# Four mixing layers over 16 images: another order of projections, scores and transposes in each pipeline step

### What is the reference?

```python
def _gn(v, G=32, eps=1e-05):                      # group norm, per image, 4 channels a group
    ...
    return ((g - m) / jnp.sqrt(s + eps)).reshape(v.shape)

def _L0_conv_ref(x, w_qkv, w_out, b_out):         # linear attention, 8 heads of 16
    qkv = x @ w_qkv
    ...
    k = jax.nn.softmax(k, axis=-1)                # over the 256 pixels
    context = jnp.einsum('bhdn,bhen->bhde', k, v)
    out = jnp.einsum('bhde,bhdn->bhen', context, q)
    ...
    return out @ w_out + b_out                    # with the two sides of the image swapped

def _L1_conv_ref(x, qkv_w, qkv_b, bias_table):    # windows of 8x8 pixels, 16 heads of 8
    ...
    attn = jnp.einsum('wihd,wjhd->whij', q, k)
    bias = bias_table[REL_IDX].transpose(2, 0, 1)
    attn = attn.reshape(n, NW, N_HEAD, WS, WS) + bias[None, None] + MASK[None, :, None]
    attn = jax.nn.softmax(attn, axis=-1).reshape(n * NW, N_HEAD, WS, WS)
    out = jnp.einsum('whij,wjhd->wihd', attn, v).reshape(n * NW, WS, c)
    ...

# x is 16 x 16 x 16 x 128, float32
x = x + _L0_conv_ref(_gn(x), L0_conv_w_qkv, L0_conv_w_out, L0_conv_b_out)
x = x + _L1_conv_ref(_gn(x), L1_conv_qkv_w, L1_conv_qkv_b, L1_conv_bias_table)
x = x + _L2_conv_ref(_gn(x), L2_conv_kernel, L2_conv_bias)   # 3x3, 8 groups, bias, relu
x = x + _L3_conv_ref(_gn(x), L3_conv_W)                      # 3x3, 32 groups
```

### What was edited?

The output projection of the window attention (`op`) and the y product of linear attention (`yp`) go ahead of the first half of the exact scores (`sb0`), which become the last work of the step on TensorE; VectorE then adds `x2` ahead of `x1`, and ScalarE squares x1 and x3 ahead of the exponentials of the first half. The v product (`v1p`) goes to bank 6, where q and k lay, in place of bank 5, and runs with the context product ahead of the transpose of the maxima. ScalarE takes the moments of the next input image after the copies of k and v, and the copy to `ctx_wo` after that of v; VectorE scales the context ahead of the copy of the transposed maxima. In the closing steps the transpose comes ahead of the values, its DMA ahead of the loads for the second convolution, and the last image has both halves of its scores and exponentials in one step (17).

```diff
--- before.py
+++ after.py
@@ -215,9 +215,9 @@
         k0_psum, v0_psum = bank4[:, 0:PIX], bank4[:, PIX:PIX + 2 * C]
         ctx_psum, m_psum, g_psum = bank4[:, 0:C], bank4[:, C:2 * C], bank4[:, 2 * C:3 * C]
         norm_psum = bank4[:, 3 * C:3 * C + 2 * 4]
-        ket_psum, y_psum, v1_psum = bank5[:, 0:2 * C], bank5[:, 0:PIX], bank5[:, 2 * C:4 * C]
+        ket_psum, y_psum = bank5[:, 0:2 * C], bank5[:, 0:PIX]
         maxt_psum = bank5[:].bitcast(F16)[0:MAXIMA, 0:2 * WS]
-        q_psum, k_psum, out_psum = bank6[:, 0:PIX], bank6[:, PIX:2 * PIX], bank6[:, 0:PIX]
+        q_psum, k_psum, out_psum, v1_psum = bank6[:, 0:PIX], bank6[:, PIX:2 * PIX], bank6[:, 0:PIX], bank6[:, 0:2 * C]
         c2_psum, c3_psum = bank7[:, 0:PIX], bank7[:, PIX:2 * PIX]
         window_table = [table_scaled[:].rearrange("p h i -> p (h i)"), p[:, 0, :], p[:, 1, :], bias_f32[:]]
 
@@ -233,6 +233,10 @@
             def tail(self):
 
                 return self.t >= IMAGES
+
+            def closing(self, stage):
+
+                return self.image(stage) == IMAGES - 1
 
             def first(self, stage):
 
@@ -331,11 +335,16 @@
                     sp.wait_ge(s_pad[2], 16 * st.this(CV2))
                     wait(sp, ev["c2p"], st.last(CV2))
                     load_shifts(2, stack2, pad2_dram)
+                if st.on(WSM) and st.tail():
+                    buf = st.image(WSM) % 2
+                    sp.wait_ge(ev["maxt"], st.this(WSM))
+                    row = q_spread[STACK:STACK + 1, buf].rearrange("p g w r i -> p (g w r i)")
+                    sp.dma_start(row.rearrange("p (a c) -> p a c", a=MAXIMA), max_t[:]).then_inc(s_maxrow, 16)
                 if st.on(PD3):
                     sp.wait_ge(s_pad[3], 16 * st.this(PD3))
                     wait(sp, ev["c3p"], st.last(PD3))
                     load_shifts(3, stack3, pad3_dram)
-                if st.on(WSM):
+                if st.on(WSM) and not st.tail():
                     buf = st.image(WSM) % 2
                     sp.wait_ge(ev["maxt"], st.this(WSM))
                     row = q_spread[STACK:STACK + 1, buf].rearrange("p g w r i -> p (g w r i)")
@@ -419,6 +428,21 @@
                     mm = pe.matmul(dst, p_lo[:, wx, sl], vh, start=False, stop=True)
                 return mm
 
+            def row_transpose(st):
+
+                pe.wait_ge(ev["max1"], st.this(WSM))
+                if st.on(LIN):
+                    pe.wait_ge(ev["ktok"], st.this(LIN))
+                else:
+                    pe.wait_ge(ev["x1"], st.last(LIN))
+                pe.transpose(maxt_psum, neg_max[:], ident16[:]).then_inc(ev["maxtp"], 1)
+
+            def first_conv(st):
+
+                pe.wait_ge(s_stack[2], 16 * TAP * st.this(CV2))
+                wait(pe, ev["outs"], st.t - CV3 + 1)
+                conv(c2_psum, conv2_w, stack2).then_inc(ev["c2p"], 1)
+
             def step(st):
                 if st.norms():
                     for i, stage in NORMS:
@@ -428,15 +452,11 @@
                     wait(pe, ev["ls"], st.last(LIN))
                     pe.matmul(norm_psum, c_("group_avg"), moments[:].rearrange("p s m -> p (s m)"),
                               start=True, stop=True).then_inc(batch_ev["gp"], 1)
-                if st.on(WPV) and st.tail():
-                    pe.wait_ge(ev["max1"], st.this(WPV))
-                    scores(1, st.image(WPV) % 2).then_inc(ev["sb1"], 1)
                 if st.on(CV3):
                     pe.wait_ge(s_stack[3], 16 * TAP * st.this(CV3))
                     wait(pe, ev["x3"], st.last(CV2))
                     conv(c3_psum, conv3_w, stack3).then_inc(ev["c3p"], 1)
-                if st.on(WPV) and not st.tail():
-                    pe.wait_ge(ev["max1"], st.this(WPV))
+                if st.on(WPV) and not st.closing(WPV):
                     scores(1, st.image(WPV) % 2).then_inc(ev["sb1"], 1)
                 if st.on(LIN):
                     pe.wait_ge(gn_ev[0]["xn"], st.this(LIN))
@@ -449,7 +469,7 @@
                     if st.first(WQK):
                         pe.wait_ge(s_w, 16 * 4)
                     pe.wait_ge(gn_ev[1]["xn"], st.this(WQK))
-                    wait(pe, ev["qklo"], st.last(WQK))
+                    wait(pe, ev["vlo"], st.last(WQK))
                     wait(pe, ev["x2"], st.last(WPV))
                     pe.matmul(q_psum, win_w[:, 0:C], xn1[:], start=True, stop=True)
                     pe.matmul(k_psum, win_w[:, C:2 * C], xn1[:], start=True, stop=True).then_inc(ev["qkp"], 1)
@@ -473,6 +493,8 @@
                     for ch in range(2):
                         mm = pe.transpose(ket_psum[:, ch * C:(ch + 1) * C], k_exp[:, ch * C:(ch + 1) * C], c_("ident"))
                     mm.then_inc(ev["ket"], 1)
+                if st.on(WSM) and st.tail():
+                    row_transpose(st)
                 if st.on(WPV):
                     pe.wait_ge(ev["vlo"], st.this(WPV))
                     pe.wait_ge(ev["plo0"], st.this(WPV))
@@ -481,61 +503,48 @@
                     values(0, st.image(WPV) % 2)
                     pe.wait_ge(ev["plo1"], st.this(WPV))
                     values(1, st.image(WPV) % 2).then_inc(ev["pv"], 1)
-                if st.on(WSM):
-                    pe.wait_ge(ev["max1"], st.this(WSM))
-                    if st.on(LIN):
-                        pe.wait_ge(ev["ktok"], st.this(LIN))
-                    else:
-                        pe.wait_ge(ev["x1"], st.last(LIN))
-                        pe.wait_ge(ev["vlo"], st.last(WQK))
-                    pe.transpose(maxt_psum, neg_max[:], ident16[:]).then_inc(ev["maxtp"], 1)
                 if st.on(LIN):
                     pe.wait_ge(ev["vtok"], st.this(LIN))
                     for ch in range(2):
                         mm = pe.matmul(ctx_psum, v_tok[:, ch, :], k_tok[:, ch, :], start=(ch == 0), stop=(ch == 1))
                     mm.then_inc(ev["ctxp"], 1)
-                if st.on(LIN):
-                    pe.wait_ge(ev["ctxs"], st.this(LIN))
-                    pe.matmul(m_psum, ctx_t[:], lin_wo[:], start=True, stop=True).then_inc(ev["mp"], 1)
                 if st.on(WQK):
-                    if st.on(LIN):
-                        pe.wait_ge(ev["ktok"], st.this(LIN))
-                    if st.on(WSM):
-                        pe.wait_ge(ev["maxt"], st.this(WSM))
+                    pe.wait_ge(ev["qklo"], st.this(WQK))
                     for wx in range(2):
                         mm = pe.matmul(v1_psum[:, wx * C:(wx + 1) * C], xn1[:, wx * C:(wx + 1) * C], win_w[:, 2 * C:3 * C],
                                        start=True, stop=True)
                     mm.then_inc(ev["v1p"], 1)
+                if st.on(WSM) and not st.tail():
+                    row_transpose(st)
+                if st.on(LIN):
+                    pe.wait_ge(ev["ctxs"], st.this(LIN))
+                    pe.matmul(m_psum, ctx_t[:], lin_wo[:], start=True, stop=True).then_inc(ev["mp"], 1)
                 if st.on(CV2) and not st.tail():
-                    pe.wait_ge(s_stack[2], 16 * TAP * st.this(CV2))
-                    wait(pe, ev["outs"], st.t - CV3 + 1)
-                    conv(c2_psum, conv2_w, stack2).then_inc(ev["c2p"], 1)
+                    first_conv(st)
                 if st.on(LIN):
                     pe.wait_ge(ev["ms"], st.this(LIN))
                     pe.matmul(g_psum, lin_wq_t[:], ctx_wo[:], start=True, stop=True).then_inc(ev["lp"], 1)
-                if st.on(WSM):
-                    pe.wait_ge(s_maxrow, 16 * st.this(WSM))
-                    if st.on(WPV):
-                        pe.wait_ge(ev["attn"], st.this(WPV))
-                    scores(0, buf).then_inc(ev["sb0"], 1)
-                if st.on(LIN):
-                    pe.wait_ge(ev["ls"], st.this(LIN))
-                    if st.on(WQK):
-                        pe.wait_ge(ev["vlo"], st.this(WQK))
-                    pe.matmul(y_psum, lin_all[:], xn0[:], start=True, stop=True).then_inc(ev["yp"], 1)
                 if st.on(WPV):
                     pe.wait_ge(ev["attn"], st.this(WPV))
                     if st.on(WQK):
-                        pe.wait_ge(ev["qklo"], st.this(WQK))
+                        pe.wait_ge(ev["vlo"], st.this(WQK))
                     for w in range(NW):
                         mm = pe.matmul(rows(out_psum)[:, w % 2 * WIN:(w % 2 + 1) * WIN, w // 2 * WIN:(w // 2 + 1) * WIN],
                                        attn[:, w // 2, w % 2].rearrange("p h q d -> p (h q d)"),
                                        c_("twice_ident"), start=True, stop=True)
                     mm.then_inc(ev["op"], 1)
                 if st.on(CV2) and st.tail():
-                    pe.wait_ge(s_stack[2], 16 * TAP * st.this(CV2))
-                    wait(pe, ev["outs"], st.t - CV3 + 1)
-                    conv(c2_psum, conv2_w, stack2).then_inc(ev["c2p"], 1)
+                    first_conv(st)
+                if st.on(LIN):
+                    pe.wait_ge(ev["ls"], st.this(LIN))
+                    if st.on(WSM):
```

(67 more changed lines are left out.)

### What did one profiled run look like?

How to read it: one execution, slowest core, us unless ns; L and a number is a source line. 1 busy time by engine, 2 the same in 40 slices (tenths; PEclk the granted TensorE clock), 3 DMA queues, 4 the chain that set the end, 5 groups by cost and what they waited for, 6 DMA issues and landing times.

```text
span 368.2 us, 9076 instructions
## 1 busy us (share of the span) xinstructions
PE 269.1 (73%) x3546; PEld 194.9 (53%) x3546; DVE 175.4 (48%) x494; ACT 150.9 (41%) x358; POOL 104.7 (28%) x66
## 2 busy tenths in 40 slices
PE   1456667788788798889898887988897785647243
PEld 0334546576666575757666665757574544324011
DVE  4234343636466565656565665656564515113110
ACT  2544335444445455464736454554545130220000
POOL 2951105050505051414234150504141414050010
PEclk9999688969899999999999999999999758586766
DMA  5913223344656766566666767657766745132502
GB/s 138 276 70 81 56 59 81 89 120 90 164 102 166 172 169 155 161 153 169 163 157 146 159 180 159 168 135 186 155 173 145 171 100 135 27 101 58 158 32 68
DMA packets 57469, 48.33 MB, mean 131 GB/s; under 512 B 22100, under 2 KB 50644, under 8 KB 57300
## 3 DMA queue, kind: packets, MB, share of 16 engines
q1 hardware_dynamic: 57428, 47.77, 52.9%
HBM read 35.49 MB, written 12.12 MB: 129 GB/s over the span
## 4 chain that ended last, share of the span: by engine, by line
PE 42%; DVE 11%; issue 11%; ACT 7%; DMA 4%; POOL 2%; SPq 1%; DVEq 0%; POOLq 0%; ACTq 0%
PE bank L377 15%; DVE neg_max L600 4%; ACT p L710 3%; PE bank L386 3%; ACT p_hi L711 3%; PE bank L443 2%; PE bank L392 2%; PE bank L495 2%; DVE xn L576 2%; POOL p_lo L824 2%; PE bank L407 2%; PE bank L404 2%; DMA stack<-xn_scratch 2%; PE bank L429 2%; PE bank L445 2%
## 5 line engine op out<-in xcount | busy, mean ns | idle before, releaser
L831 POOL TENSOR_TENSOR rstd<-var_eps,minus_half 128x4 f32<-128x4 f32 x21 | 21.2, 1008 | 216.8 <-DVE var_eps L567 213.8
L824 POOL TENSOR_TENSOR p_lo<-p,p_hi 128x1024 f16<-128x1024 f32 x32 | 67.4, 2126 | 30.6 <-DVE xn L576 30.6
L377 PE MATMUL bank<-stack,conv_w 128*32 128x256 f32 x768 | 56.5, 434 | 14.5 <-DMA stack<-xn_scratch 14.5
L600 DVE TENSOR_REDUCE neg_max<-bank 128x16 f16<-128x1024 f32 x32 | 38.9, 1219 | 26.4 <-PE bank L407 26.4
L710 ACT ACTIVATE p<-bank 128x1024 f32<-128x1024 f32 x32 | 32.8, 1023 | 41.3 <-PE bank L392 41.1
L377 PEld LDWEIGHTS bank<-stack,conv_w 128*32 128x32 f32 x768 | 23.7, 121 | 33.8 <-DMA stack<-xn_scratch 15.8
L404 PE MATMUL bank<-k_stack,q_spread 96*128 96x64 f16 x512 | 36.1, 196 | 0.0
L407 PE MATMUL bank<-mirror,bias 128*128 128x64 f16 x512 | 36.0, 196 | 0.0
L407 PEld LDWEIGHTS bank<-mirror,bias 128*128 128x128 f16 x512 | 34.6, 100 | 2.2 <-issue 0.8
L404 PEld LDWEIGHTS bank<-k_stack,q_spread 96*128 96x128 f16 x512 | 35.1, 100 | 1.0 <-issue 0.4
L715 ACT ACTIVATE squared<-x_all 128x256 f32<-128x256 f32 x48 | 19.8, 411 | 33.3 <-DVE x_all L694 31.0
(11 more groups left out here) (92 smaller groups left out, 517.9 us busy)
## 6 DMA issues: line engine op xcount, KB each, us to landing
stack<-xn_scratch SPq DMA_DIRECT2D x96, 161.0 KB, 3.4
q_spread<-q_scratch SPq DMA_DIRECT2D x48, 256.0 KB, 4.2
xn_scratch<-xn SPq DMA_DIRECT2D x32, 162.0 KB, 2.2
k_stack<-k_scratch SPq DMA_DIRECT2D x48, 64.0 KB, 1.9
k_scratch<-k_split SPq DMA_DIRECT2D x16, 128.0 KB, 2.1
q_scratch<-q_split SPq DMA_DIRECT2D x16, 128.0 KB, 2.8
out_ct<-out_sb SPq DMA_DIRECT2D x16, 128.0 KB, 1.8
x_all<-in_x SPq DMA_DIRECT2D x1, 1024.0 KB, 13.0
```

What stands on the lines that cost most here:

```text
L377: mm = pe.matmul(dst[QC * g:QC * (g + 1)], weights[:, dy, g, :], stack[:, g, dy:dy + SIDE, 0:SIDE], start=(dy == 0), stop=(dy == TAP - 1))
L600: dve.tensor_reduce(neg_max[:, cut], s_b[c][:].rearrange("p (a j) -> p a j", j=WS), AX_X, ALU.max, negate=True).then_inc(ev[f"max{c}"], 1)
L824: pool.tensor_tensor(p_lo[:, wx, :], p[:, wx, :], p_hi[:, wx, :], ALU.subtract).then_inc(ev[f"plo{wx}"], 1)
```

### How fast was the old version?

| | us |
|---|---|
| device time, median of 3 runs (lowest to highest) | 366.88 (366.8 to 367.89) |
| profiled execution, its own time | 370.05 |
| span of its profile | 368.2 |
| TensorE busy (matmul) | 269.1 (73%) |
| VectorE busy | 175.4 (48%) |
| ScalarE busy | 150.9 (41%) |
| GpSimd busy | 104.7 (28%) |
| TensorE share of the chain of waits | 42% |

### Did it help?

The edit saved 5.8% of the run time.

The kernel went from 366.84 us (median of 4 runs, 366.23 to 367.89) to 345.68 us (4 runs, 343.64 to 348.1). The ratio is 0.9423, 95% interval [0.9349, 0.9497]: 21.2 us faster, where 24 us were forecast. Executions more than 1.5% above the fastest of the same kernel are left out of all ratios here, but not out of the medians.

A forecast was written before the change was run, and what follows sets the result against it. The prediction took one chain through TensorE, with short waits for the other engines, to bound the steady steps. It summed 18 us from some 12 full steps and 6 us from the closing steps to 24 us: 343 us, range 334 to 354.

The forecast's parts named there:

- a clock that the forecast took as unchanged: Whole kernel: nothing is removed, so the clock and the DMA traffic per image were to stay as they were.
- 0.9 of the 1.21 us come back, 0.3 stays: End of a step: TensorE's 1.21 us idle shrinks by about 0.9; 0.3 stays, output projection waiting for low v.
- The v and context products fill the middle, 0.6 us a step: Middle of a step: these products fill TensorE's waits of 0.30 and 0.38 us, about 0.6 us of it real.
- 1.5 us a step over 12 steps, 18 us: Full steps: end and middle savings together give 1.5 us a step, 18 us over some 12 full steps.
- A cap by the loads of q: Guard scores of a shorter step: q copies must land before them though issued later; may cap the gain, unpriced.
- The closing steps give 6 us: Steps 16 to 18: row of maxima leaves the chain, 5.7 us, plus about 1 us, less some; counted 6 us.
- The strongest case for slower: Later exponentials delay second pair, guard scores and maxima by over 1.21 us: 0.4 us a step net, about 372; slower 0.04.

### Why was the prediction right, and where it was not?

The forecast was 343 us (334 to 354) and the kernel took 345.68 us, 366.84 us before. What was to be gained in a steady step, and why, was right; that the sum came so close is partly luck. The steady steps (6 to 15, in which all stages of the pipeline run) gave far less than the forecast had for a step, and the steps ahead of them more, in part by a clock that the forecast took as unchanged.

**Main cause.** TensorE no longer idles at the end of each step. Before, ScalarE did two exponentials of 1.02 us each before it squared x1, and the averaging matmul that opens the next step waited 1.21 us for that square. VectorE's squares of x2, which it needs too, ended within 0.1 us of it, as the output projection stood behind the scores. The change brings both forward, and no run took them apart. With the scores put last alone (and the additions and squares ordered to suit), the time fell to 0.9693 of the kernel before, about half of the 5.8% of the whole change, and steady steps that nothing else disturbed took 15.8 instead of 16.94 us. In the changed kernel the same wait was 0.19 us. In the traces the whole change gained 8.89 us up to step 6, 8.26 us in steps 6 to 15 and 4.75 us from step 16 on; the scores last alone gained 8.47 and 6.27 us in the first two stretches, and nothing in the third.

**"0.9 of the 1.21 us come back, 0.3 stays": direction right, size low.** The wait fell by 1.02 us. With the three DMAs of 256 KB left out that load the spread q of each image (the q loads), the scores last alone made a step 15.78 us, 1.16 us less. The output projection's wait for the low part of v, which was to cost the 0.3 us, doesn't stand among TensorE's waits in the steady steps of the changed kernel; it came in step 16, with 1.85 us.

**"The v and context products fill the middle, 0.6 us a step": right only where nothing else binds.** With the q loads left out, the step was 15.78 us without this part and 15.24 us with it, 0.54 us. With the loads, this part alone left ten steady steps at 170.02 us, against 169.31 us before; what was saved in the middle was waited for at the row of score maxima that a DMA brings (4.9 us in five waits) and at the stack of shifted images that the first convolution reads (2.3 us in two). On top of the scores last, with the loads, it gave at most 2 us in the ten steps.

**"1.5 us a step over 12 steps, 18 us": this is the step that failed.** Ten steady steps gave 8.26 us, 0.83 each. A cap by the loads of q was named, by the wait of the guard scores for them, but no price was put on it and the sum didn't hold it. With these loads left out of the changed kernel it took 12.6 us less (0.9079 against 0.9423 of the time before), 8.65 us of it in the steady steps, which fell from a mean of 16.1 us to an even 15.24 us. In the kernel before, leaving them out gave nothing (ratio 1.0047 [0.9996, 1.0098], nine of ten steady steps still 16.94 us or just under). So the gain of about 1.7 us a step, 16.94 less 15.24, was made and 0.86 us of it given back: the step became short enough for a transfer that had slack to come due. The slack was small: at the turn from step 8 to 9 the guard scores of the kernel before came 6.5 us behind the issue of the q loads and waited for nothing, those of the changed kernel 5.8 us behind it, after a wait, so the loads had some 0.7 us to spare against a gain of 1.7 us. The loads are also issued later in their step, as the forecast expected (14.86 in place of 14.25 us behind its start at that turn). Two waits show the cap, from 112 to 262 us: 5.6 us ahead of the guard scores, which read the loaded q, and 4.2 us ahead of the first convolution, which the forecast didn't name. The second is indirect. At that turn the store of xn2, the normalised image that this convolution needs, is issued 2.3 us behind the q loads in place of 4.4 us; the median time to landing of such stores rose from 2.2 to 3.3 us over the span, and was 2.1 us with the q loads left out; the loads back, which wait for the store, start later. The Trainium skill, in "DMA: Bandwidth & Descriptors", section "Queues, rings and completion order", says that on each DMA engine the descriptors of one issuing queue are consumed in ring order, and SyncE has one such queue; by that rule the descriptors of a store issued right behind 768 KB of loads are taken up behind theirs on each engine that both use. The trace agrees, with 3.3 us against 2.2 us, though the loads' traffic, their place in the queue and their issue time were not separated.

**What made up for it: the first steps.** The traces gained 8.89 us up to step 6. Only ten steps are full ones; if the forecast's other two of "some 12" are steps 4 and 5, these gave 6.19 us, steps 4 to 15 together 14.45 us of the 18, and the 2.70 us of the steps ahead of them were not in the sum at all. One part is the same shortening of the step. Another is TensorE's granted clock, which the forecast took to stay because no work is removed: that held in the steady steps, at 1.00 in both kernels, but not here. The kernel before ran steps 4 and 5 at a mean of 0.82 and 0.91 and took 37.72 us for them, where two steady steps take 33.88 us; the changed kernel ran them at 1.00 and 0.90, in 31.53 us, where two of its steps with nothing else binding take 30.48 us. An estimate from these rows is that the kernel before lost 3.8 us there to the clock and the changed one about 1 us to the clock and the q loads, so that some 2.8 us of the gain are time no longer lost. No run fixed the clock, so this share is read from the traces and not shown by an experiment, and the stretch up to step 6 took 109.55 us, 2.6 us less, in the kernel before without the q loads. The five traces with the scores last took 101.16 to 103.70 us for it.

**"The closing steps give 6 us": right in its mechanism, and in size as far as the runs can tell.** With both other parts in and the closing steps as they were, the time was 0.9586 of the kernel before; the whole change is at 0.9423, a difference of 6.0 us, of which the two intervals leave 1 to 11 us. The row of maxima, which TensorE waited for 7.8 us there in two waits and 5.0 us in the kernel before, isn't waited for in steps 16 and 17 of the changed kernel. The gain is nearly all in step 17 (22.53 us before, 17.24 after). Step 16 became slower, 21.41 against 19.86 us: it has a wait of 2.0 us ahead of the guard scores, which is gone with the q loads left out, and the one of 1.85 us for the low part of v, and a granted clock of 0.68 against 0.73. Against the kernel before, the stretch from step 16 gained 4.75 us.

**The strongest case for slower**, later exponentials that push the second pair and the guard scores, didn't come: with the q loads left out, the guard scores had no such wait in the steady steps.

The move to another bank is what let the v product run early. The Trainium skill, in "PSUM — Partial Sum Buffer", section "PSUM bank collisions raise a hardware error", has the rule to guard PSUM by bank and quadrant with semaphores and not by address, and by that rule the v product in bank 5 has to wait until VectorE has copied the transposed maxima out of other columns of that bank. The kernel before holds this wait in its semaphores; in bank 6 the v product waits for the readers of q and k instead. No run here touches a bank from two engines at once, so none shows the collision itself.

### What carries over to other kernels?

In a pipelined step, put last on the engine that binds the work whose result is needed latest, and let the results that open the next step go first on every engine: here that was 1.16 us of a 16.94 us step, where no transfer bound. Before summing such gains over the steps, take each transfer that has slack and subtract the gain from the slack: a step shortened by 1.7 us made loads bind that cost nothing before, and they took back half of it. Two parts that each save time don't add once a third resource binds, and the part that looks worthless may only be covered: the v part gave 0.54 us a step with the loads away and 0.2 us at most with them.

### What did the runs show of the hardware?

The granted clock of step 2 of the pipeline (14 to 18 us from about 39 us on) went with the early order of work. The three kernels with both parts ran it at 1.00 and the one with the v part alone at 0.87, while the four with the old place of the v product ran it at 0.69 to 0.82. That is one trace of each kernel, and a correlation. In step 1, with the same 28 matmuls in all eight, TensorE had been busy 9.28 to 9.29 us in the first four and 7.37 to 8.65 us in the others. From 32 to 40 us, just before step 2, TensorE had been busy 3.39 of 8 us in the kernel before, at a mean of 0.88, and 3.97 of 8 us in the changed one, at 1.00. A clock at 0.82 for one step of the kernel before came with 19.28 us in place of 16.94.

Stores issued close behind large loads landed later. The output store, issued right ahead of that of xn2, took 1.8 us (median) in the kernel before and 3.6 us in the changed one, where it is issued 1.9 us behind the start of the three q loads at the turn shown; with these loads left out of the changed kernel the longest of its 16 took 1.8 us.

At a granted clock of 1.00, steady steps that no transfer binds repeat closely (15.21 to 15.25 us in all ten, 16.83 to 16.98 us in the kernel before); with the loads binding they scatter from 15.24 to 17.12 us at the same clock. A scatter of that kind at full clock was here the sign that a transfer set the pace; a single step at a lower clock (18.41 us at 0.93, among steps of 16.94 us) scatters too, so the clock has to be read beside it.
